# One scan without breaks: semaphores that count through all samples instead of a meeting of the engines after each

**Profile.** How to read it: one execution, slowest core, us unless ns; L and a number is a source line. 1 busy time by engine, 2 the same in 40 slices (tenths; PEclk the granted TensorE clock), 3 DMA queues, 4 the chain that set the end, 5 groups by cost and what they waited for, 6 DMA issues and landing times. The chain is left out here.

```text
span 18945.7 us, 211662 instructions
## 1 busy us (share of the span) xinstructions
PE 14650.8 (77%) x65784; PEld 6393.9 (34%) x65784; DVE 14298.9 (75%) x10538; ACT 8746.5 (46%) x14516; POOL 11458.3 (60%) x5940
## 2 busy tenths in 40 slices
PE   7887789778887788777886878867888778875554
PEld 4433433243333433234332443324333343321102
DVE  2227888578886788867887688877888678888994
ACT  3245445544465344743456434564346544473332
POOL 3225865676465854758547575477655686474662
PEclk9988899888978888888887889878897889885555
DMA  2227676656765667666776567665676567767774
GB/s 85 83 82 187 178 191 161 173 162 189 193 176 167 164 187 192 181 165 169 190 185 184 157 182 187 166 190 161 188 192 174 171 166 192 190 180 177 185 183 111
DMA packets 1553812, 3220.25 MB, mean 170 GB/s; under 512 B 286864, under 2 KB 718800, under 8 KB 1551184
## 3 DMA queue, kind: packets, MB, share of 16 engines
q1 hardware_dynamic: 1552720, 3206.71, 63.7%
HBM read 2474.94 MB, written 731.12 MB: 169 GB/s over the span
## 5 line engine op out<-in xcount | busy, mean ns | idle before, releaser
L1872 POOL TENSOR_TENSOR HC<-H,BR 128x1024 f32<-128x1024 f32 x3072 | 7303.1, 2380 | 5188.7 <-DVE H L1705 3250.2
L1705 DVE TENSOR_TENSOR_SCAN H<-dA,CR,PU 128x1024 f32<-128x1024 f32 x2304 | 5401.7, 2344 | 580.8 <-ACT CR L1124 196.6
L794 PE MATMUL PU<-PT,SELB 96*128 96x512 bf16 x6144 | 2263.2, 457 | 2709.7 <-DVE H L1705 2026.3
L1124 ACT ACTIVATE dA<-dA,A 128x1024 f32<-128x1024 f32 x3072 | 3504.1, 1142 | 1637.1 <-DMA dA<-dld 1625.2
L1491 DVE TENSOR_TENSOR PU<-PU,BR 128x1024 f32<-128x1024 f32 x3072 | 3729.0, 1214 | 517.1 <-PE PU L794 496.8
L794 PE MATMUL PB<-RA,RB 128*128 128x64 f32 (+3 forms) x9120 | 2843.7, 463 | 76.2 <-ACT RB L1124 43.3
L794 PE MATMUL PY<-HC,CB 128*32 128x256 f32 x24576 | 2397.6, 469 | 100.2 <-POOL HC L1872 86.3
L794 PEld LDWEIGHTS PU<-PT,SELB 96*128 96x128 bf16 x6144 | 517.7, 104 | 4391.6 <-issue 3642.2
L1705 DVE TENSOR_TENSOR_SCAN H<-dA,PU 128x1024 f32<-128x1024 f32 x768 | 1754.3, 2284 | 184.8 <-POOL HC L1872 58.0
L794 PEld LDWEIGHTS PB<-RA,RB 128*128 128x128 f32 (+2 forms) x9120 | 1455.0, 196 | 1289.1 <-issue 1168.6
L794 PE MATMUL PB<-RA 128*128 128x384 f32 (+2 forms) x4272 | 1636.2, 518 | 15.8 <-ACT RA L1124 15.1
(11 more groups left out here) (175 smaller groups left out, 18020.9 us busy)
## 6 DMA issues: line engine op xcount, KB each, us to landing
dA<-dld SPq DMA_DIRECT2D x3072, 512.0 KB, 6.4
PT<-ptd SPq DMA_DIRECT2D x2304, 64.0 KB, 4.4
BR<-bcd SPq DMA_DIRECT2D x256, 512.0 KB, 7.8
ptd<-RA SPq DMA_DIRECT2D x176, 576.0 KB, 4.6
y0d<-RA SPq DMA_DIRECT2D x512, 192.0 KB, 9.0
RA<-y0d SPq DMA_DIRECT2D x128, 768.0 KB, 6.4
yd<-YS SPq DMA_DIRECT2D x768, 128.0 KB, 5.3
tkd<-RB SPq DMA_DIRECT2D x256, 262.0 KB, 4.0
```

What stands on the lines that cost most here:

```text
L794: return nc.tensor.matmul(out, w, x, start=start, stop=stop, skip_group_check=True)
L1124: return ac.activation(out, in_, f, **kw)
L1705: v.tensor_tensor_scan(h, a, x, 0.0 if first else K.CR[:, gi:gi + 1], MUL, ADD).then_inc(S["s_scan"], 1)
L1872: po.tensor_tensor(K.HC[:, w % NHC, :], K.H[:, w % NH, :], K.BR[:, (w // 24) % NBR, 1, :], MUL).then_inc(S["s_mulC"], 1)
```

**Old kernel.**

| | us |
|---|---|
| median of 3 runs (18929.5 to 18950.66) | 18936.0 |
| profiled execution, its own time | 18947.48 |
| its span, first to last instruction | 18945.7 |
| mean granted TensorE clock, share of full speed | 0.822 |

**Computes.**

```
layer 0: xz = x W_in; xl, z = split(xz); xc = silu(depthwise 3x3 conv(xl))
         two scan directions of a state-space recurrence with 32 states, 6 heads of 64 (chunked form)
         y = (y0 + y1) * silu(z);  out = x + y W_out;  out + mlp(out)
layer 1: left half of the channels: bn, 3x3 conv, bn, relu, 3x3 conv, bn, relu, 1x1 conv, relu
         right half: layernorm, in_proj, depthwise conv, silu, then four scan directions k = 0..3
         h[t] = exp(delta[t] A) h[t-1] + (delta[t] u[t]) B[t];  y[t] = sum over 16 states of C[t] h[t]
         k = 1, 3 run over the transposed image, k = 2, 3 backwards
         sum of the four, layernorm, * silu(z), out_proj, concat, channel shuffle, + x
```

**Change tried.** Semaphores are no longer cleared between rounds. Each sample has an object `Sample` whose `at` adds to a count what all earlier samples have raised (`RAISED`, or for shared semaphores the sequence of stages). The meeting of the engines and the clearing stand once, at the end of the program (`through`). The scan's units are counted on through all eight samples, so the rings and the fetches ahead go on from one sample's last unit into the next one's first.

The round boundary moves in stage f: a round begins at f.split of piece 8. The second half of f of a sample now stands beside the first units of its own scan. For this f goes through the pieces for directions 1 and 3 first (`kk = 1 - p // 8`), and the scan takes the directions in the order 1, 3, 0, 2. Fetches of the scan now wait for the stores that they read. At the start of stage a, all engines but PE wait until f of the sample before is done (`begin`, with a new entry "f" in `ENDS` and `END_DMAS`).

There are nine rounds instead of ten. g and h of the last sample stand in the last round beside the end of its own scan: strips go from 7 down to 0, in the order in which direction 2, which runs backwards, gives them, and each strip waits for the scan's stores (`summed`).

```diff
-UNITS = [(k, c, d, g) for k in range(4) for c in (range(4) if k < 2 else range(3, -1, -1))
+UNITS = [(k, c, d, g) for k in (1, 3, 0, 2) for c in (range(4) if k < 2 else range(3, -1, -1))
          for d in range(6) for g in range(4)]
...
+    def __init__(self, K, r):
+        NB, X = K.NB, K.samples
+        steps = start_of()
+        rest = steps.index(("f.split", 8, 0))
+        self.start = [(X[r - 1], step) for step in steps[rest:]] if 1 <= r <= NB else []
+        self.start += [(X[r], step) for step in steps[:rest]] if r < NB else []
+        self.end = [(X[n], step) for n in ((r - 2,) if r < NB else (r - 2, r - 1)) if n >= 0 for step in end_of()]
+        last = r * NU if r < NB else r * NU + LAG + 1
+        self.slots = [(X[r - 1], ("s", u, p)) for u in range((r - 1) * NU, last) for p in range(3)] if r else []
...
+def begin(e, X):
+    if X.n == 0:
+        e.wait_ge(X.K.S["b_dve"], SETUP["b_dve"])
+    else:
+        X.K.samples[X.n - 1].take_over(e, "f")
...
     def fetch_de(u):
-        k, c, d, g = UNITS[u]
+        k, c, d, g = UNITS[u % NU]
         if u >= NA:
             sp.wait_ge(S["s_scan"], u - NA + 1)
+        Z, at = stored(u)
+        if d % 3 == 0 and g == 0:
+            sp.wait_ge(*Z.at(f"dl{at % NDL}", 16 * (at // NDL + 1)))
...
-    clear(K)
-        run_round(K, pre=(0, 0))
-        run_round(K, scan=(0, 0), pre=(1, 1))
-        for i in range(1, NB - 1):
-            run_round(K, scan=(i, i % 2), fin=(i - 1, 1 - i % 2), pre=(i + 1, 1 - i % 2))
-        run_round(K, scan=(NB - 1, 1), fin=(NB - 2, 0))
-        run_round(K, fin=(NB - 1, 1))
+        for r in range(NB + 1):
+            run_round(K, r)
+        through(K)
```

More of the change, by code:

```diff
@@ L188 @@
[L188 to L192, removed]
@@ L379 @@
-        "c000000000000000000000000000000000"),
-}
-def merged(start, end, kind, engine):
-    left = iter(start)
-    steps = []
-    for step, n in zip(end, AMID.get((kind, engine), [0] * len(end))):
-        steps += itertools.islice(left, n)
-        steps.append(step)
-    out, left = [], iter(steps + list(left))
-    slots = [("s", u, p) for u in range(NU + LAG + 1) for p in range(3)]
+        "ZZZZZZZZZZZZZZZZw2010000000200010000000000000G000000m00000000m0000000000000m00000000000000m000000m000000000000"
@@ L394, in merged @@
+        "0c000000000000c00000000000000000000"),
+}
+def merged(start, end, slots, kind, engine):
+    if (kind, engine) in AMID:
+        left, side = iter(start), []
+        for step, n in zip(end, AMID[kind, engine]):
+            side += itertools.islice(left, n)
+            side.append(step)
+        side += left
+    else:
+        side = start + end
+    out, left = [], iter(side)
     for slot, n in zip(slots, TAKEN.get((kind, engine), [0] * len(slots))):
@@ L493 @@
         "hi0": {"h": 128}, "hi1": {"h": 384}, "ho0": {"h": 64}, "ho1": {"h": 64}}
-class Round:
-    def __init__(self, K, scan=None, fin=None, pre=None):
-        self.K, self.scan, self.fin, self.pre = K, scan, fin, pre
-        self.phases = (tuple("abcd") if pre else ()) + (tuple("gh") if fin else ()) + (tuple("ef") if pre else ()) + \
-            (("s",) if scan else ())
-        self.start = start_of() if pre else []
-        self.end = end_of() if fin else []
-        self.kind = "last" if pre is None else "first" if fin is None else "middle"
-        self.banks, last, turn = {}, {}, 0
-        d = next((n for n, step in enumerate(self.start) if step[0] == "d.begin"), 0)
-        for step in self.start[:d] + self.end + self.start[d:]:
-            for j, (name, n) in enumerate(emptied(*step)):
-                if pre and fin and step[0][0] in "gh":
-                    bank = NP - 1
-                else:
-                    turn = (turn + 1) % (NP - 1 if pre and fin and step[0][0] == "d" else NP)
-                    bank = turn
-                self.banks[step, j] = bank, last.get(bank)
-                last[bank] = self.at(name, n, step[0][0])
-    def order(self, engine):
-        if self.scan is None:
-            return self.start + self.end
-        return merged(self.start, self.end, self.kind, engine)
-    def at(self, name, n, phase):
-        if name in SHARED:
-            of = SHARED[name]
-            for f in self.phases:
-                if f == phase:
-                    break
-                n += of.get(f, 0)
-        return self.K.S[name], n
@@ new lines, with sequence, __init__, at @@
+for _name, _of in DMAS.items():
+    if _of and "s" not in _of:
+        RAISED[_name] = sum(_of.values())
+def sequence(NB):
+    for r in range(NB + 2):
+        yield from ((r, f) for f in "abcd" if r < NB)
+        yield from ((r - 2, f) for f in "gh" if r >= 2)
+        yield from ((r, f) for f in "ef" if r < NB)
+class Sample:
+    def __init__(self, K, n):
+        self.K, self.n, self.par = K, n, n % 2
+        self.banks = {}
+    def at(self, name, n, phase=None):
+        n += SETUP.get(name, 0)
+        if name not in SHARED:
+            return self.K.S[name], n + self.n * RAISED[name]
+        for m, f in sequence(self.K.NB):
+            if (m, f) == (self.n, phase):
+                return self.K.S[name], n
+            n += SHARED[name].get(f, 0)
@@ L540, in before, with take_over, take_banks, order @@
         return self.banks[step, j][1]
-    def landed(self, name):
-        of = SHARED[name] if name in SHARED else DMAS[name]
-        return sum(of.get(f, 0) for f in self.phases)
+    def take_over(self, e, phase):
+        for name, n in ENDS[phase]:
+            e.wait_ge(*self.at(name, n, phase))
+        for name in END_DMAS[phase]:
+            of = (SHARED[name] if name in SHARED else DMAS[name])[phase]
+            e.wait_ge(*self.at(name, of, phase))
+def take_banks(samples):
+    NB = len(samples)
+    start, end, last, turn = start_of(), end_of(), {}, 0
+    d = next(n for n, step in enumerate(start) if step[0] == "d.begin")
+    for r in range(NB + 2):
+        steps = [(r, step) for step in start[:d]] if r < NB else []
+        steps += [(r - 2, step) for step in end] if r >= 2 else []
+        steps += [(r, step) for step in start[d:]] if r < NB else []
+        beside = 2 <= r < NB
+        for n, step in steps:
+            for j, (name, m) in enumerate(emptied(*step)):
+                if beside and step[0][0] in "gh":
+                    bank = NP - 1
+                else:
+                    turn = (turn + 1) % (NP - 1 if beside and step[0][0] == "d" else NP)
+                    bank = turn
+                samples[n].banks[step, j] = bank, last.get(bank)
+                last[bank] = samples[n].at(name, m, step[0][0])
+class Round:
+    def __init__(self, K, r):
[5 more added lines that the diff above has]
+        self.end = [(X[n], step) for n in ((r - 2,) if r < NB else (r - 2, r - 1)) if n >= 0 for step in end_of()]
+        self.kind = "first" if r == 1 else "middle" if r < NB else "last"
+        last = r * NU if r < NB else r * NU + LAG + 1
+        self.slots = [(X[r - 1], ("s", u, p)) for u in range((r - 1) * NU, last) for p in range(3)] if r else []
+    def order(self, engine):
+        return merged(self.start, self.end, self.slots, self.kind, engine) if self.slots else self.start
 def upper(t):
@@ L581, in __init__ @@
         self.S.update({n: ctx.enter_context(nc.semaphore("d_" + n)) for n in DMAS})
+        self.samples = [Sample(self, n) for n in range(NB)]
+        take_banks(self.samples)
         self.xTd = dram("xTd", (2, 96, L))
@@ L1101, in tensor_round @@
           "h.final": h_final}
-    for name, i, p in R.order("PE"):
-        if name in do:
-            do[name](i, p)
+    return do
 def scalar_setup(K):
@@ L1124, in act, with a_begin @@
         return ac.activation(out, in_, f, **kw)
+    def a_begin(_, p):
+        begin(ac, X)
     def a_turn(i, p):
@@ L1343, in f_steps @@
         if i == 0 and u >= NR:
[L1344 to L1347 removed]
+            ac.wait_ge(*X.at("f_sum", u - NR + 1))
+            ac.wait_ge(*X.at(f"dl{u % NDL}", 16 * (u // NDL)))
+        ac.wait_ge(*X.at("f_dt", 4 * p + part + 1))
+        act(K.R0[u % NR][:, strip(i)], X.bank(("f.steps", p, part))[0:96, :], ACT.Identity,
             bias=K.vec("dtb1", (kk + 2 * h) * 2 + m)).then_inc(S["f_st"], 1)
     def f_soft(p, _):
[L1352 removed]
+        ac.wait_ge(*X.at("f_st", 4 * p + 4))
         for u in range(2 * p - 2, 2 * p + 2):
@@ L1435, in scalar_round @@
           "g.var": g_var, "h.gates": h_gates, "h.final": h_final}
-    for name, i, p in R.order("ACT"):
-        if name in do:
-            do[name](i, p)
+    return do
 def vector_setup(K):
@@ L1758, in vector_round, with gpsimd_steps @@
           "g.total": g_total, "g.mean": g_mean, "h.gates": h_gates}
-    for name, i, p in R.order("DVE"):
-        if name in do:
-            do[name](i, p)
-def gpsimd_round(K, R):
+    return do
+def gpsimd_steps(K, X):
     po, S = K.nc.gpsimd, K.S
     def a_begin(_, p):
+        begin(po, X)
         for i in range(27):
@@ L1886, in gpsimd_round @@
```

(28 more changed lines are left out.)

1043 lines of the change are left out of this document (532 added, 511 removed).

**Effect.** The kernel now needs 2.4% less time.

The changed kernel takes 18,472.2 us (median of 4 runs, 18,464.2 to 18,485.5); the kernel before took 18,933.9 beside it (18,929.5 to 18,950.7). The ratio is 0.9755, with a 95% interval from 0.9738 to 0.9772: 2.4% faster. The forecast was 18,370 with a range from 17,850 to 18,850. The profiled execution took 18,471.7, with a span of 18,469.9 against 18,945.7: 475.8 us less, where the sum of the forecast had 563.

What follows compares the result with a forecast made beforehand. It saw no single bound: stages with different bounds beside the scan, and a serial stretch at each crossing. Terms -100 - 360 - 40 - 63 = -563 took 18,947.5 to 18,384, or 18,370 us at the runs' median; range 17,850 to 18,850.

Steps and rivals of the forecast that it cites:

- First round: Up to the first scan: half of f (83 us) and the meeting (some 17 us) leave it, -100 us.
- The crossings: From one sample's scan to the next in rounds 2 to 7: 60 us less each, -360 us for six.
- stage sum of the forecast: Middle period priced stage by stage: 2120 + 140 - 61 + 5 = 2204 against 2256, so -52 us.
- second estimate: Middle period: the crossing's 56 us of DVE at 82% cost 69, so the period is 2189, -67 us.
- The second half of f, +140, and `begin`, +5: Per middle period: f beside scan units 0 to 27 costs 140 us, the wait at stage a's start 5 us.
- 136: Us from a sample's last scan to the next sample's first in rounds 2 to 7, predicted to go at each crossing.
- b, 22 units fewer, -61: Stage b in a middle period: it loses 22 scan units at 2.8 us each, -61 us.
- The rival by which b is a chain and gains nothing: Stage b doesn't get shorter, so the period is 2265 and the total 18,890; chance 0.12.
- Round 1: First sample's scan to the next sample's first scan: 2045 against 2090 us, about -40 us.
- The end: Last sample's first scan to program end: 1506 + 44 + 60 + 150 = 1760 against 1823 us, -63 us.
- That all is hidden: Rival: f's second half beside the scan, and the last strips, cost nothing; total 17,820; chance 0.13.
- That POOL and DVE block each other: Rival in f beside the scan, units 0 to 27: POOL needs 82 us more a sample; 19,030 or 19,550; chance 0.06.

**Why the prediction was right, and where it was off.**

*First round* (-100): measured -100.2. Half of f and the meeting leave it. The run in which f stays gives the parts: 20.7 for the meeting (forecast 17), 79.5 for f (83).

*The crossings.* The stage sum of the forecast gave -52 for a period, and -47.4 came. I then averaged that with a second estimate, which priced the crossing's DVE work at the share that DVE has over the whole scan (82%), and took -60. That step failed. The work did not land at an average place: it landed beside f, where DVE is at 90% and POOL at 96% (the forecast's own sign, DVE above 90% in the first 130 us, came out at 89.8%). Averaging cost 48 of the 87 us that are missing (6 x 8), the terms of the stage sum 28 (6 x 4.6) and round 1 15; the end gave 4 back.

The terms of that sum one by one:
- *The second half of f, +140, and `begin`, +5.* Measured: 121 up to the first mark of stage a, `begin` included, and nothing in front of DVE's first memset. But the crossing gave back 107 and not 136, so 29 more stand in front of the next first scan. I had costed that stretch at nothing ("the rest shift by a few"). POOL's subtractions were cut elsewhere than the forecast had it: 38 of 64 stood behind the last scan in the kernel before (7968 to 8102), so only 26 beside it; after the change 36 stand beside the end of one scan (9862 to 10,093.3) and 29 beside the start of the next, one counted in both by the cut. f beside the scan costs 121 + 29 = 150 a sample against 145: right in sum, wrong in place.
- *b, 22 units fewer, -61.* Measured -53. Between the marks 72 scans start instead of 93, 21 fewer, which makes 2.5 us a unit instead of 2.8. The rival by which b is a chain and gains nothing is out.
- *The meeting.* Its price in a period stood inside the 136; the runs put it at 0 to 5 us, and with the clears at 11 to 15.

*Round 1* (-40): measured -24.6. The forecast's own terms make -45, which it rounded to -40. By the timeline 11 multiplications of f stand between the second last and the last scan of the sample, not 7, and the crossing takes 59 us instead of 42. The scan up to there takes 2006 us, where the forecast's terms make 2003.

*The end* (-63): measured -66.7, and here two sizes were off and cancel, which is luck. Windows of the scan instructions alone (length, DVE's busy time with them, granted clock, DMA share, GB/s), from the last sample's first scan to its last, cut at unit 129, from where on neither kernel has g and h of sample 6 beside it. Before:

```profile
17123.10:17724.00 600.90, 299.30 (x129) 0.54 0.75 185
17724.00:18626.40 902.40, 593.24 (x254) 0.50 0.71 180
```

After:

```profile
16714.00:17344.80 630.80, 299.14 (x129) 0.56 0.79 199
17344.80:18317.10 972.30, 593.07 (x254) 0.51 0.74 184
```

f's half adds 30 (37 against the run in which f stays, whose first 129 units take 593.4) where the forecast had 44. The strips add 70 where it had 60: 902.3 without them beside the scan, in the run with g and h behind it. The tail, from the last scan's start, is 152.8 (150). Its chain in the changed kernel, from the last scan's sum on, goes in the same steps as in the earlier trace rows:

```profile
18326.57 18.47 issue
18345.04 15.26 PE PB L848 x48
18360.31 19.64 issue
```

*The rivals.* That all is hidden is out: computing DVE's multiplication twice costs 652 us and one of POOL's two subtractions twice 403 (medians), so f beside the scan is not hidden. That POOL and DVE block each other is true in kind, and not at the price of that rival. Instructions of POOL and DVE in the second half of f in the changed kernel (from 7881, columns as in the earlier trace rows; DVE's 12 multiplications take 30.7 us in all):

```profile
L1929 POOL TENSOR_TENSOR HC<-H,BR x22: 2342/2352/3338, 7881.8 to 7999.8; 128x1024 f32<-128x1024 f32 x22
...
L1546 DVE TENSOR_TENSOR PU<-PU,BR x25: 1198/1206/1222, 7880.4 to 8004.5; 128x1024 f32<-128x1024 f32 x25
L1546 DVE TENSOR_TENSOR RA<-T,RB x4: 1447/2798/3759, 7885.3 to 7982.8; 96x1024 f32<-96x1024 f32 x4
L1546 DVE TENSOR_TENSOR RA<-RA,RB x4: 1190/3228/4904, 7938.8 to 7969.5; 96x1024 f32<-96x1024 f32 x4
```

With POOL doubled, the same multiplications of DVE are longer, though nothing of them was changed:

```profile
L1547 DVE TENSOR_TENSOR RA<-T,RB x4: 2843/3526/6431, 8084.4 to 8198.6; 96x1024 f32<-96x1024 f32 x4
L1547 DVE TENSOR_TENSOR RA<-RA,RB x4: 1443/3258/3295, 8146.9 to 8180.7; 96x1024 f32<-96x1024 f32 x4
```

DVE's multiplication takes 1.19 us where nothing stops it, not the 1.89 that I took as its lower bound. Beside POOL it takes 2.56 on average here, and 3.45 with POOL doubled (41.4 us for 12). POOL's product is 2.35 for most and 3.3 for some. DVE's product by B, which has one operand in PSUM, stays between 1.19 and 1.29 in all 3072 of the changed kernel. The Trainium skill ("SBUF — State Buffer", section "SBUF: two separate sides") says that of DVE with two SBUF inputs and a GpSimd operation that reads SBUF, the one that starts first gets the ports and the other blocks. The durations agree: only the instructions with two operands in SBUF stretch, on both engines. That this is the cause was argued from the durations; no run took the shared operands away. What the forecast missed is that DVE pays too, and the larger part: 12 multiplications at 1.4 us over 1.19 are 16 us, while POOL pays some 12 (22 products at 2.52 instead of the 2.34 of stage b, 28 subtractions at 2.17 instead of 1.89). The 2.75 that the forecast took for a multiplication holds this, so the sum did not suffer; that it came near, between a lower bound that was wrong and the mean of one row, is luck.

**What to carry to other kernels.**

A gap at a seam is worth what its work costs where it goes, so price it stage by stage, by the shares of the engines in the stage that takes it; a whole scan's mean share flatters. Count what a moved boundary does on each engine's own order: POOL lagged DVE by several parts, and the cut fell elsewhere on it. And separate the meeting from what it stands for: here the meeting cost at most 5 us of a 136 us seam and its clears some 10, while the half of a stage in front of it, the store and the first fetches made up the rest.

**What the runs showed of the hardware that was not expected.**

- A meeting of all engines in the middle of full work cost a period about 2 us at most (2211.2 against 2209.0 on average, where single periods of the changed kernel scatter from 2203.6 to 2216.6), though DVE stood for 3.8; 155 clears and a second meeting brought that to 11, where DVE stood for 15.6.
- An elementwise product of two SBUF tiles on DVE ran from 1.19 to 6.43 us at one shape, and its mean rose from 2.56 to 3.45 us with more of POOL's work beside it. The one with a PSUM operand had a median of 1.21 us in both runs, and never took over 1.3.
